# Graph attention on one Trainium2 core: seven slices of 448 sources in place of eight of 400

### What is the reference?

```python
def _attention(x, row, col, n_nodes):
    scores = jnp.sum(x[row] * x[col], axis=-1)
    scores = jax.nn.leaky_relu(scores, negative_slope=0.2)
    w = jax.nn.softmax(scores, axis=0)
    msgs = w[:, None] * x[col]
    return jax.ops.segment_sum(msgs, row, num_segments=n_nodes)
...
h = jnp.maximum(_layernorm(x, axis=-1), 0.0)
x = x + _L2_gnn_ref(h, ...)   # twice: h = relu(h @ W + b); h = _attention(h, row=src, col=dst); then h @ W2 + b2
h = jnp.maximum(_layernorm(x, axis=-1), 0.0)
x = x + _L3_gnn_ref(h, ...)   # two aggregations over the adjacency with self loops
```

### What does the change do?

The number of slices falls from eight to seven and a slice grows from 400 to 448 sources, so 3136 of the 3200 padded columns are worked on (3125 hold nodes). As seven is odd, the buffer pair of a slice now depends on the layer too, the even and odd slices are counted apart (EVENS, ODDS), the loops take three pairs of steps with no single step after them, and the last 64 columns of HT are set to zero. The carving follows from the same expressions: EARLY goes from 10 to 11, NEXT from 20 to 22, GONE from 23 to 25. GONE is now the last tile, so its diagonal is added by an operation of its own.

```diff
@@ -59,8 +59,10 @@
...
 
-SLICES = 8
-SW = NPAD // SLICES
+SLICES = 7
+SW = 448
+EVENS = (SLICES + 1) // 2
+ODDS = SLICES // 2
 TURN_EVERY = 3
...
@@ -137,12 +139,12 @@
...
     top = take(2)[0:1, 0:1]
-    neg_top = take(SLICES)
+    neg_top = take(SLICES + 1)[:, 0:SLICES]
     least = take(2)[:, 0:1]
-    wts = take(SLICES)
-    sums = take(SLICES)
+    wts = take(SLICES + 1)[:, 0:SLICES]
+    sums = take(SLICES + 1)[:, 0:SLICES]
     total = take(2)
-    scale8 = take(SLICES)
+    scale8 = take(SLICES + 1)[:, 0:SLICES]
     bcol = take(2)
...
@@ -389,6 +391,8 @@
...
 
+    last_diagonal = A[:, TILES - 1, (TILES - 1) * P:]
+
     def diagonal(a, b):
...
@@ -475,10 +479,11 @@
...
                 c = i * 2
-                load(c, 0)
-                load(c + 1, 1)
-        sp.wait_ge(s_hls, SLICES)
-        sp.wait_ge(s_hlv, SLICES)
+                load(c, l)
+                load(c + 1, 1 - l)
+            load(SLICES - 1, l)
+        sp.wait_ge(s_hls, 2 * EVENS)
+        sp.wait_ge(s_hlv, 2 * ODDS)
         sp.wait_ge(s_xbb, 2 * BLOCKS)
...
@@ -576,6 +581,9 @@
...
             pool.wait_ge(s_back[w], 16)
+            if b == TILES:
+                b -= 1
+                pool.tensor_tensor(last_diagonal, last_diagonal, ident16, ALU.add)
             pool.tensor_tensor(diagonal(a, b), diagonal(a, b), ident16.unsqueeze(1).broadcast_to([P, b - a, P]),
...
@@ -727,8 +735,9 @@
...
                 c = i * 2
-                exps(c, 0)
-                exps(c + 1, 1)
+                exps(c, l)
+                exps(c + 1, 1 - l)
+            exps(SLICES - 1, l)
             act.wait_ge(s_fs, 3 * l + 1)
...
@@ -930,11 +939,14 @@
...
 
-                    pe.wait_ge(s_hlv if c % 2 else s_hls, SLICES // 2 * l + c // 2 - 1)
+                    if c % 2:
+                        pe.wait_ge(s_hlv, ODDS * l + c // 2 - 1)
+                    else:
+                        pe.wait_ge(s_hls, EVENS * l + c // 2 - 1)
                 pe.matmul(psum[:, c % 4, 0:SW], wmat[:, l, :], XT[:, c * SW:(c + 1) * SW], start=True, stop=True)\
                     .then_inc(s_hl, 1)
-            pe.wait_ge(s_hls, SLICES // 2 * (l + 1))
-            pe.wait_ge(s_hlv, SLICES // 2 * (l + 1))
+            pe.wait_ge(s_hls, EVENS * (l + 1))
+            pe.wait_ge(s_hlv, ODDS * (l + 1))
 
...
@@ -990,15 +1002,14 @@
...
             pe.wait_ge(s_hts, PIECES * (l + 1))
-            with pe.Fori(0, (SLICES - 2) // 2) as i:
+            with pe.Fori(0, SLICES // 2) as i:
                 c = i * 2
-                step(c, 0)
-                step(c + 1, 1)
-            step(SLICES - 2, 0)
+                step(c, l)
+                step(c + 1, 1 - l)
             turn_peak(SLICES - 1)
...
             for j in range(TILES):
-                weighted(SLICES - 1, 1, j)
+                weighted(SLICES - 1, l, j)
 
...
@@ -1316,8 +1327,7 @@
...
                           ident16.unsqueeze(1).broadcast_to([P, TILES - 1, P]), ALU.add).then_inc(s_self, 1)
-        lastd = A[:, TILES - 1, (TILES - 1) * P:]
-        dve.tensor_tensor(lastd, lastd, ident16, ALU.add).then_inc(s_self, 1)
+        dve.tensor_tensor(last_diagonal, last_diagonal, ident16, ALU.add).then_inc(s_self, 1)
 
...
@@ -1440,6 +1450,7 @@
...
         dve.wait_ge(s_agg, 2 * 4 * BLOCKS)
+        dve.memset(HT[:, SLICES * SW:], 0.0)
         for l in range(2):
...
@@ -1513,20 +1524,19 @@
...
                 if j % SBANKS == 0:
-                    edges(0, 0, j)
+                    edges(0, l, j)
                 masked_waits(0, j)
-                masked(0, j)
-            with dve.Fori(0, (SLICES - 2) // 2) as i:
+                masked(l, j)
+            with dve.Fori(0, SLICES // 2) as i:
                 c = i * 2
-                step(c, 0)
-                step(c + 1, 1)
-            step(SLICES - 2, 0)
+                step(c, l)
+                step(c + 1, 1 - l)
             slice_peak(SLICES - 1)
...
             for j in range(TILES):
-                weights(SLICES - 1, 1, j)
-            slice_sum(SLICES - 1, 1)
+                weights(SLICES - 1, l, j)
+            slice_sum(SLICES - 1, l)
 
...
```

### Where does the old version spend its time?

One profiled execution on the slowest core, in us unless ns is written; L12 is line 12 of the kernel. 1 busy time (PEld: TensorE's weight loads), 2 busy tenths in 40 slices (PEclk: granted clock), 3 DMA queues, 4 the chain that ended last, 5 costly groups with the idle time before them and its releaser, 6 DMA issues.

```text
span 1517.4 us, 21936 instructions
## 1 busy us (share of the span) xinstructions
PE 1312.7 (87%) x6094; PEld 755.0 (50%) x6094; DVE 1009.6 (67%) x3288; ACT 536.0 (35%) x990; POOL 74.7 (5%) x66
## 2 busy tenths in 40 slices
PE   1677777779886999999599999998999999949998
PEld 1221111146663677777355555554555555437775
DVE  8899888845554433334488878885888888763333
ACT  6445776632222310100343334452334443331000
POOL 5000000001112000000200000000000000030000
PEclk9987555579998999999699999999999999969999
DMA  2000000043343000010713333341233332590011
GB/s 53 1 0 1 0 1 0 1 140 126 125 156 114 1 0 1 0 44 0 143 39 71 80 81 68 68 103 34 65 72 68 71 79 61 220 339 0 0 35 34
DMA packets 196327, 94.64 MB, mean 62 GB/s; under 512 B 165047, under 2 KB 189854, under 8 KB 196254
## 3 DMA queue, kind: packets, MB, share of 16 engines
q1 hardware_dynamic: 196254, 93.82, 22.4%
HBM read 27.49 MB, written 25.36 MB: 35 GB/s over the span
## 4 chain that ended last, share of the span: by engine, by line
PE 70%; DVE 18%; issue 5%; DVEq 3%; ACT 3%; POOL 1%; DMA 0%; SPq 0%; ACTq 0%; POOLq 0%
PE psum L801 26%; PE psum L963 18%; PE psum L953 18%; DVE adjacency L1175 7%; DVE arena L1148 4%; PE psum L886 2%; DVEq L1175 2%; PE psum L819 1%; DVEq L1164 1%; PE psum L831 1%; PE psum L934 1%; PE psum L825 1%; DVE arena L1273 1%; DVE arena L1271 1%; ACT arena L656 1%
## 5 line engine op out<-in xcount | busy, mean ns | idle before, releaser
L801 PE MATMUL psum<-adjacency,arena 128*128 (+1 forms) x3000 | 433.1, 302 | 38.0 <-issue 15.5
L801 PEld LDWEIGHTS psum<-adjacency,arena 128*128 128x128 f16 x3000 | 292.2, 99 | 168.8 <-issue 52.3
L953 PE MATMUL psum<-arena 128*128 (+1 forms) x800 | 319.6, 501 | 1.6 <-ACT arena L709 1.6
L963 PE MATMUL psum<-adjacency,arena 128*128 128x400 f32 x800 | 315.4, 503 | 3.4 <-DVE adjacency L1473 3.4
L757 PE MATMUL psum<-arena 125*128 125x500 f16 x400 | 193.7, 539 | 85.0 <-DVE arena L1148 77.7
L1473 DVE CUSTOM_DVE_ANT_0 adjacency<-adjacency 128x400 f32<-128x400 f32 x400 | 224.9, 571 | 16.8 <-ACT adjacency L724 6.9
L1466 DVE CUSTOM_DVE_ANT_0 adjacency<-adjacency,psum 128x400 f32<-128x400 f16 x400 | 225.2, 565 | 7.5 <-PE psum L953 5.0
L724 ACT ACTIVATE adjacency<-adjacency,arena 128x400 f32<-128x400 f32 x400 | 209.5, 615 | 46.4 <-DVE arena L1490 46.4
L963 PEld LDWEIGHTS psum<-adjacency,arena 128*128 128x128 f32 x800 | 152.1, 191 | 123.0 <-issue 6.3
L953 PEld LDWEIGHTS psum<-arena 128*128 128x128 f32 x800 | 147.6, 189 | 111.3 <-issue 3.6
L605 ACT ACTIVATE arena<-psum 128x500 f16<-128x500 f32 x276 | 161.6, 587 | 100.6 <-PE psum L757 50.7
(11 more groups left out here) (167 smaller groups left out, 815.9 us busy)
## 6 DMA issues: line engine op xcount, KB each, us to landing
adjacency_by_src<-adjacency SPq DMA_DIRECT2D x5, 4000.0 KB, 12.8
adjacency<-adjacency_by_src SPq DMA_DIRECT2D x2, 8000.0 KB, 22.4
x_after_l<-arena SPq DMA_DIRECT2D x10, 320.0 KB, 4.9
arena<-x_after_l SPq DMA_DIRECT2D x10, 320.0 KB, 3.6
arena<-in_x SPq DMA_DIRECT2D x8, 320.0 KB
adjacency<-adjacency_by_src SPq DMA_DIRECT2D x1, 2400.0 KB, 10.8
adjacency<-adjacency_by_src SPq DMA_TRANSPOSE x80, 4.3
out<-arena SPq DMA_DIRECT2D x4, 320.0 KB, 2.6
```

Source lines behind the costliest of these rows:

```text
L801: last = pe.matmul(psum[:, bank, 0:HALF], parts_of(p)[:, tt // BT, k, tt % BT, :], A[:, tt, ds(c * BW + h * HALF, HALF)], start=start, sto ...
L953: pe.matmul(psum[:, j % SBANKS, 0:SW], HT[:, j * P:(j + 1) * P], HT[:, ds(c * SW, SW)], start=True, stop=True).then_inc(s_s, 1)
L963: pe.matmul(psum[:, 5 + b, 0:SW], H[:, j, :], Z[b][:, j, :], start=(j == 0), stop=(j == TILES - 1))\
```

### How long did it take before?

| what | us |
|---|---|
| median of three runs | 1521.45 |
| the profiled execution's own time | 1519.52 |
| its span in the trace | 1517.4 |
| PE busy | 1312.7 (87%) |
| DVE busy | 1009.6 (67%) |
| ACT busy | 536.0 (35%) |
| POOL busy | 74.7 (5%) |
| L953, scores, PE | 319.6 (x800) |
| L963, weighted products, PE | 315.4 (x800) |
| L1466, mask and row maxima, DVE | 225.2 (x400) |
| L1473, weights and row sums, DVE | 224.9 (x400) |
| L724, exponentials, ACT | 209.5 (x400) |

### What was expected?

TensorE, busy without a gap, was taken to set the pace in both attention layers. 1521.45 - 12.4 (columns, slice boundaries) - 1.0 (small operations) + 2.6 (after attention) = 1510.6 us, range 1506.5 to 1515.5.

### What happened to the run time?

Change in run time: -0.82%.

The changed kernel takes 1507.65 us (median of four runs, 1506.36 to 1508.86), the kernel before 1521.12 us beside it: a ratio of 0.9918, 95% interval 0.9903 to 0.9934. That is 13.5 us less. The profiled execution of the changed kernel took 1506.36 us, its span is 1504.3 us, 13.1 less than before.

What follows compares the result with a forecast made beforehand.

Steps and rivals of the forecast that it cites:

- TensorE's columns: Both attention layers: 3136 columns in place of 3200 and one fixed part fewer save 6.2 us a layer, 12.4 for both.
- Fewer slices: Attention layers: one slice's fixed 0.65 us fewer in each layer, counted inside the 6.2 us a layer.
- One product, one ReLU and one scaling fewer: In each layer, one of each operation fewer saves about another 0.5 us, 1 us in all.
- What comes back after attention: After attention, an eleventh tile in the second reload (2.3 us) and diagonal work (0.3 us) lie on the path: +2.6 us.
- GpSimd's powers waited for this reload: After attention, GpSimd adds the second reload's diagonals before the norm's powers; TensorE resumes only after these, at 1357.68 us.
- The rival: Attention slices: 448-row transposing loads make a slice wait, 40 us instead of 38.25; 24.5 us back, 1535 us; slower 0.04.

### Why was the prediction right, and which terms missed?

The prediction was 1510.6 us, 10.85 less than the 1521.45 before; measured were 1507.65 us, 13.5 less than the 1521.12 beside it. Direction and range held; single terms were off, and some 4 us of what the traces show came by chance.

**The main cause: TensorE's columns.** The prediction said that TensorE sets the pace, and that 3136 columns in place of 3200 and one slice boundary fewer save 6.2 us a layer. The slice period was forecast as 38.25 us and is 38.21; layer 1 fell from 280.51 to 274.33 us, by 6.18. With seven slices but score products widened so that TensorE streams as many columns as before, a slice took 38.95 us and the kernel 1518.48 us against 1519.4 (ratio 1.0002): by the trace, 5.24 us of the gain went back in each layer, 10.5 in all. With eight slices narrowed to 392 sources, and so 3136 columns with no slice fewer, the kernel took 1508.83 us against 1519.4 (ratio 0.9939). The measured outcome is thus mainly 2% fewer fp32 columns on the engine that was busy without a gap, worth 10.5 us.

**Fewer slices.** The prediction put one boundary of 0.65 us fewer a layer into the same term. With the columns given back, a layer with full clock at its end took 277.9 us; the layer before was 280.64 with some 1.9 us of slow clock in its last 50 passes (18.74 us against 50 x 0.336), so 278.7 without. That leaves 0.8 to 0.9 us a layer. The kernel with eight slices of 392 says the same from the other side: its second layer took 273.68 us and the changed kernel's 272.62, both at full clock at the end, 1.1 us for one slice fewer. Small, as said.

**One product, one ReLU and one scaling fewer.** This was set at 0.5 us a layer, 1 us in all, and was too large. From one layer to the next the time fell by 0.34 us, and from the first feature product to the first score from 8.17 to 8.00. A product fewer hardly helps when each is longer: seven feature products took 7.24 to 7.29 us where eight took 7.33 to 7.40, and seven scalings of 448 columns 2.64 us at the end of layer 1 where eight of 400 took 2.81.

**What comes back after attention.** Forecast was +2.6 us, for an eleventh tile in the second reload and its diagonal; the stretch grew by 3.47, from 31.73 to 35.20 us. The step that failed is the size of that tile: 2.3 us each, taken from one reading of the reload before, as if its time followed the tiles alone. The reload took 25.8 us, 2.8 more than before, and its diagonals 0.2 more; the other 0.4 us lie between the start of the powers and the first product (6.55 us, 6.16 before). Why the reload took 0.5 us more than forecast stays open. Two reloads on the queues at once are not shown to be the reason: the first landed 2.8 us after the second was issued in the changed kernel and 0.7 us after in the one with the powers moved ahead, and the second took 25.8 and 25.9 us. With the second reload cut back to ten tiles it took 24.1 us, where the kernel before needed 23.0 for ten: the same amount of data varies by about 1 us. That GpSimd's powers waited for this reload, as the prediction said, is shown: with the powers ahead of the wait the stretch fell from 35.20 to 29.75 us. What the prediction read loosely is what TensorE then waits for. It isn't the end of all five powers: VectorE went on after the first of them (1337.60 to 1338.88 us), and TensorE began 0.22 us behind VectorE's operation that ended at 1343.93. The Trainium skill (DMA: Bandwidth & Descriptors, Specifications) gives a ceiling of 435 GB/s for the way into SBUF. The trace agrees: while the reloads ran most slices showed 410 to 432 GB/s, and in the three slices of 1 us in which both were under way 368 to 431, no more than with one. The same table gives about 358 GB/s as the limit of HBM for a core; the trace went beyond that.

**What the sum did not have.** Two differences between the two traces do not belong to the change. The first feature product began 2.29 us earlier (741.74 us, 744.03 before), behind code that does all but the same work in both kernels; in six traces, these two and those of four variants, it began between 741.74 and 745.06 us. And the last 50 passes of layer 2 ran at the full clock in the changed kernel's trace (19.04 us), where layer 1 had 20.74: 1.7 us. The traces of the variants show either form, 19.04 twice in the one with widened scores and 20.74 twice in those with ten tiles in the second reload and with the powers moved. Those two make -4.0 us of the span's -13.1, and without them the change is worth -9.1 by the traces. That is less than the forecast 10.85, as the return was larger and the small terms smaller; the number lies inside the range either way. The terms give the same: 12.4 us for the columns and boundaries and 0.5 for the small operations, less 3.5 for the return and 0.4 in the rest of the kernel, is 9.0. The medians say 13.5, with an interval of about 10 to 15 us; how much of that is such chance can't be told from single traces.

**The rival.** The way to a slower kernel was that transposing loads of 448 rows become slow enough for a slice to wait. They landed after 4.5 us, 4.3 before, and the slice period held no such wait.

### What carries over to other kernels?

Where an engine is busy without a gap, count what it streams, padding too: cutting 3200 columns to 3136 was worth 10.5 us of 1521, and two slices fewer (one a layer) about 2. A larger working tile that lies over other data is paid for when that data comes back; look at which engine waits for the reload and what else stands in its queue, for the powers of a norm that needed nothing from the reload stood ready for 6 us before it let them start (1331.5 to 1337.6 us). Moving them ahead gave 5.45 us of that stretch; an addition on GpSimd then ran beside a VectorE operation that TensorE waited for and held it for 2.4 us, so look at what the moved work makes meet. When a change is worth less than 1%, compare stretch by stretch: traces of kernels that do the same work there differed by up to 3.3 us ahead of the change and by 1.7 us at a layer's end through the clock.

### What did the runs show of the hardware that was not expected?

- The gap of about 2 us in TensorE's work before the last 50 passes of a layer was followed in some traces by 1.70 us lost to the clock (20.74 against 19.04 us; granted clock 0.72 against 1.00 in the first 6 us), and in others not, at the same code. The Trainium skill (TensorE: Matmul & The Clock Gate, What's actually happening) says that the amount of work done at the lower clock varies from run to run of one kernel. The traces fit that, with 20.74 and 19.04 us in the two layers of one execution; no kernel was traced twice.
- A VectorE operation on 7 or 8 elements a partition took 0.23 us in the changed kernel, and 1.93 us before, 2.07 with the second reload cut back to ten tiles and 2.25 with GpSimd's powers ahead of the second reload, whenever GpSimd's addition of the diagonals was running. In the changed kernel that addition began during the seven scalings instead, which took 5.21 us in place of 2.63. With the powers moved, the second addition did the same to an operation on 640 elements, 3.02 us in place of 0.60. The timeline with ten tiles and that of the changed kernel, VectorE alone:

```profile
1313.21 2.07 DVE L1550 TENSOR_SCALAR arena<-arena 128x7 f32<-128x7 f32 x1
1315.32 2.63 DVE L1554 TENSOR_SCALAR adjacency<-adjacency,arena 128x448 f32<-128x448 f32 x7
```

```profile
1310.32 0.23 DVE L1550 TENSOR_SCALAR arena<-arena 128x7 f32<-128x7 f32 x1
1310.58 5.21 DVE L1554 TENSOR_SCALAR adjacency<-adjacency,arena 128x448 f32<-128x448 f32 x7
```

  The Trainium skill (SBUF — State Buffer, SBUF: two separate sides) describes an exclusive lock on a port pair shared by VectorE and GpSimd, held for the whole instruction. The trace agrees: VectorE's operation ends with GpSimd's (1315.28 and 1312.42 + 2.84 = 1315.26 us with ten tiles).
- VectorE stood still at turns of its loop over the slices, and the trace names nothing that it waited for: 0.3 to 0.4 us in the first layer and 2.9 us twice in the second, in the kernel before and in the changed one alike. TensorE's slices took no longer for it. With eight slices of 392 two turns of the first layer took 4.36 and 4.43 us, and there TensorE lost some 1.3 us each time. What sets the length stays open.
